# Gated cross-attention and a ternary feed-forward on one core: the queues' order within a tile laid out anew

### What does this kernel compute?

```
q_c = layernorm(x) @ W_dq;  kv_c = ctx @ W_kvc             # 96 and 64 wide
q = [q_c @ W_uq, rope(q_c @ W_qr)];  k = [kv_c @ W_uk, rope(kv_c @ W_kr)]   # 16 heads
s = q k^T * scale, only where seg-8 <= key <= seg, else -1e30
x = x + tanh(g0) * (softmax(s) @ (kv_c @ W_uv)) @ W_o
bit(u, W, b) = act_quant(rms_norm(u)) @ ternary(W).T + b   # 8-bit rows, ternary weights
h = layer_norm(gelu(silu(bit(layernorm(x), w1, b1)))) * ln_g + ln_b    # 1024 wide
x = x + tanh(g1) * bit(h, w2, b2)
```

### What does the change do?

Each engine's body is written out for the four steps, with feed-forward pieces at new places; functions over two halves are called by half, `attn_out` by quarters (`part`). The latents have a second room for odd tiles, which lies in the buffer of the folded weights. The body runs for 13 values of f with all that isn't there left out, in place of `after()`, and all tiles use the same banks. Waits are added that keep buffers apart in the new order.

```diff
-        latT = sb("latT", [P, PAIRS, P])
+        latT_room = sb("latT_room", [P, PAIRS, P])
+        latT = (latT_room, wfold[:, :, :].rearrange("p h n -> p (h n)")[:, 0:PAIRS * P].rearrange("p (j s) -> p j s", s=P))
...
-        def run_tiles(body, after):
-            for f in range(F):
+        def run_tiles(body):
+            for f in range(F + LAST_LAG + 1):
                 body(f)
-            after()
...
-            return {F - 3: bank_pair, F - 2: bank_pair, F - 1: bank_swap}.get(c, bank_ff[:, 1, :])
+            return bank_ff[:, 1, :]
...
-            return bank_swap[:, 0:D] if last_tile(c) else bank_ff[:, 0, 0:D]
+            return bank_ff[:, 0, 0:D]
...
+            def floor_h(c):
                 pool.wait_ge(h_sumsq, c + 1)
+                if c >= 1:
+                    pool.wait_ge(h_scale, c)
                 link(small(hs(MS), hs(SQ), eps1, ALU.add))
+                floor(hs, h_floor)
+            def invert_h(c):
+                link(small(hs(RRMS), hs(MS), neg_half, ALU.pow))
...
+                k, n = 0, step_no(f, 0)
+                if 1 <= n < N + 1:
+                    normalise(*behind(f, k, 1), kts)
+                if n + AHEAD < N:
+                    add_rope_step(*ahead(f, k))
...
+                if there(f, 3):
+                    floor_h(f - 3)
+                k, n = 1, step_no(f, 1)
+                if there(f, 3):
+                    invert_h(f - 3)
+                if there(f, 3):
+                    dequantise_h(f - 3)
+                if 1 <= n < N + 1:
+                    normalise(*behind(f, k, 1), kts)
+                if there(f, 2):
+                    root_h(f - 2)
+                if n + AHEAD < N:
+                    add_rope_step(*ahead(f, k))
...
+                k, n = 2, step_no(f, 2)
+                if 1 <= n < N + 1:
+                    normalise(*behind(f, k, 1), kts)
+                if n + AHEAD < N:
+                    add_rope_step(*ahead(f, k))
...
+                if there(f, 1):
+                    floor_x(f - 1)
+                if there(f, 3):
+                    add_bias(f - 3)
+                k, n = 3, step_no(f, 3)
+                if 1 <= n < N + 1:
+                    normalise(*behind(f, k, 1), kts)
+                if there(f, 1):
+                    invert_x(f - 1)
+                if there(f, 1):
+                    dequantise_x(f - 1)
+                if n + AHEAD < N:
+                    add_rope_step(*ahead(f, k))
...
+            def tanh(c, i):
+                act.wait_ge(z_done, 2 * c + i + 1)
+                nc.scalar.activation(bank_ff[:, i, :], z[:, slot(c), halves[i]], ACT.Tanh, scale=0.5).then_inc(tanh_done, 1)
...
+            def gelu(c, i):
+                act.wait_ge(silu_done, 2 * c + i + 1)
+                nc.scalar.activation(z[:, slot(c), halves[i]], z[:, slot(c), halves[i]], ACT.Gelu, scale=0.5).then_inc(gelu_done, 1)
...
-                if f > 0:
...
-                nc.scalar.copy(latT[:, 2 * k:2 * k + 2, :],
+                if f > 1:
+                    act.wait_ge(attn_ready, f - 1)
...
+                    k, n = 0, step_no(f, 0)
+                    if there(f, 2):
+                        copy_x1(f - 2)
+                    if lag + 1 <= n < N + lag + 1:
+                        copy_latT(*behind(f, k, lag + 1))
+                    if lag <= n < N + lag:
+                        copy_probT(*behind(f, k, lag), kts)
...
+                    if n < N:
                         exponentials(f, k, kts)
                         prepare(f, k)
...
+                    if there(f, 2):
+                        tanh(f - 2, 0)
+                    k, n = 1, step_no(f, 1)
+                    if lag + 1 <= n < N + lag + 1:
+                        copy_latT(*behind(f, k, lag + 1))
+                    if there(f, 2):
+                        tanh(f - 2, 1)
+                    if lag <= n < N + lag:
+                        copy_probT(*behind(f, k, lag), kts)
+                    if there(f, 2):
+                        gelu(f - 2, 0)
+                    if there(f, 2):
+                        ask_gelu()
+                    if there(f, 2):
+                        gelu(f - 2, 1)
...
+                    if n < N:
+                        exponentials(f, k, kts)
+                        prepare(f, k)
+                    k, n = 2, step_no(f, 2)
+                    if lag + 1 <= n < N + lag + 1:
+                        copy_latT(*behind(f, k, lag + 1))
+                    if lag <= n < N + lag:
+                        copy_probT(*behind(f, k, lag), kts)
...
+                    if n < N:
+                        exponentials(f, k, kts)
+                        prepare(f, k)
+                    if there(f, 3):
+                        copy_h(f - 3)
+                    k, n = 3, step_no(f, 3)
+                    if there(f, 1):
+                        centre_x(f - 1)
+                    if lag + 1 <= n < N + lag + 1:
+                        copy_latT(*behind(f, k, lag + 1))
+                    if lag <= n < N + lag:
+                        copy_probT(*behind(f, k, lag), kts)
+                    if there(f, 2):
+                        sum_squares(f - 2)
...
+                    if n < N:
+                        exponentials(f, k, kts)
+                        prepare(f, k)
...
+            def attn_out(c, part):
+                pe.wait_ge(latT_copied, c * STEPS + part + 1)
                 if c == 0:
-                    pe.wait_ge(m_copied, H // 4)
-                elif last_tile(c):
-                    pe.wait_ge(pair_turned, N)
-                elif steps[0] == 0:
-                    pe.wait_ge(silu_done, 2 * c)
-                for j in range(2 * steps[0], 2 * steps[-1] + 2):
-                    last = nc.tensor.matmul(attn_bank(c), latT[:, j, :], m_sb[:, j, :],
+                    pe.wait_ge(m_copied, STEPS)
+                if part == 0:
+                    if c >= 1:
+                        pe.wait_ge(silu_done, 2 * c - 1)
+                for j in range(2 * part, 2 * part + 2):
+                    last = nc.tensor.matmul(attn_bank(c), latT[c % 2][:, j, :], m_sb[:, j, :],
                                             start=(j == 0), stop=(j == PAIRS - 1))
-                if steps[-1] == STEPS - 1:
+                if part == STEPS - 1:
                     last.then_inc(attn_ready, 1)
...
+                    k, n = 0, step_no(f, 0)
+                    if there(f, 4):
+                        down(f - 4)
...
+                    if n < N:
+                        scores(f, k, kts)
...
+                    if there(f, 2):
+                        transpose_x(f - 2)
+                    if lag <= n < N + lag:
+                        transpose_probs(*behind(f, k, lag), kts)
+                    if n + AHEAD < N:
+                        project(*ahead(f, k))
+                    if there(f, 2):
+                        up(f - 2)
+                    if lag <= n < N + lag:
+                        values(*behind(f, k, lag), kts)
...
+                    k, n = 1, step_no(f, 1)
...
+                    if n < N:
+                        scores(f, k, kts)
...
+                    if lag <= n < N + lag:
+                        transpose_probs(*behind(f, k, lag), kts)
+                    if n + AHEAD < N:
+                        project(*ahead(f, k))
+                    if there(f, 1):
+                        attn_out(f - 1, 0)
+                    if lag <= n < N + lag:
+                        values(*behind(f, k, lag), kts)
...
+                    k, n = 2, step_no(f, 2)
+                    if there(f, 1):
+                        attn_out(f - 1, 1)
...
+                    if n < N:
+                        scores(f, k, kts)
...
+                    if lag <= n < N + lag:
+                        transpose_probs(*behind(f, k, lag), kts)
+                    if there(f, 1):
+                        attn_out(f - 1, 2)
+                    if n + AHEAD < N:
+                        project(*ahead(f, k))
+                    if there(f, 3):
+                        transpose_h(f - 3)
+                    if there(f, 1):
+                        attn_out(f - 1, 3)
+                    if lag <= n < N + lag:
+                        values(*behind(f, k, lag), kts)
...
+                    k, n = 3, step_no(f, 3)
...
+                    if n < N:
+                        scores(f, k, kts)
...
+                    if lag <= n < N + lag:
+                        transpose_probs(*behind(f, k, lag), kts)
+                    if n + AHEAD < N:
+                        project(*ahead(f, k))
+                    if lag <= n < N + lag:
+                        values(*behind(f, k, lag), kts)
...
+                    k, n = 0, step_no(f, 0)
+                    if there(f, 3):
+                        absmax_h(f - 3)
+                    if 1 <= n < N + 1:
+                        invert_sums(*behind(f, k, 1))
+                    if n < N:
                         softmax_max(f, k, kts)
```

(53 more changed lines are left out.)

326 lines of the change are left out of this document (104 added, 222 removed).

### What does the profiler show before the change?

The page is one execution under the profiler, slowest core; times in us unless marked ns, Lnnn a source line. Parts: engine busy times, 40 slices in busy tenths (PEclk is TensorE's granted clock), DMA queues, the critical chain, the costliest instruction groups (busy, mean ns, idle before and its releaser), DMA issues.

```text
span 271.0 us, 4303 instructions
## 1 busy us (share of the span) xinstructions
PE 203.3 (75%) x1352; PEld 160.1 (59%) x1352; DVE 172.0 (63%) x403; ACT 147.9 (55%) x443; POOL 149.0 (55%) x230
## 2 busy tenths in 40 slices
PE   0599789999794978697689769975997596574133
PEld 0477777778683866486468547854785474342121
DVE  1333777638477577669746974597369767517970
ACT  3211235874529646956575657565756597532611
POOL 0122775354864387577647764776477667406440
PEclk9999999999898999999979997999799999977655
DMA  6999940000000000000000000000000000000000
GB/s 123 263 289 414 410 184 1 2 0 4 0 0 2 0 2 0 2 0 0 22 0 0 11 13 0 4 17 3 2 1 19 1 2 0 19 2 16 3 21 29
DMA packets 5740, 12.76 MB, mean 47 GB/s; under 512 B 912, under 2 KB 2768, under 8 KB 5456
## 3 DMA queue, kind: packets, MB, share of 16 engines
q1 hardware_dynamic: 5056, 11.70, 12.9%
q10 hardware_dynamic: 656, 0.73, 1.3%
HBM read 11.38 MB, written 1.05 MB: 46 GB/s over the span
## 4 chain that ended last, share of the span: by engine, by line
PE 50%; DVE 24%; issue 12%; POOL 7%; ACT 4%; DMA 3%; DVEq 0%; ACTq 0%; POOLq 0%
PE bank_ff L957 12%; PE bank_pair L861 7%; PE bank_score L918 7%; DVE z L1233 4%; PE bank_lat L942 4%; DVE h L1263 4%; PE bank_swap L864 3%; PE bank_prob L930 3%; DMA wkvc<-in_wkvc 3%; POOL h_small L488 2%; DVE neg_max L1327 2%; POOL prob_room L551 2%; PE bank_score L913 2%; DVE qcat L1158 2%; DVE z L1239 2%
## 5 line engine op out<-in xcount | busy, mean ns | idle before, releaser
L551 POOL TENSOR_TENSOR prob_room<-prob_room,rsum 128x512 f32<-128x512 f32 x32 | 34.2, 1069 | 47.4 <-DVE rsum L1335 46.8
L729 ACT ACTIVATE prob_room<-bank_score,neg_max 128x128 f32<-128x128 f32 x128 | 45.4, 374 | 7.9 <-DVE neg_max L1327 7.5
L462 POOL TENSOR_TENSOR qcat<-qcat,turned 64x256 f32<-64x256 f32 x32 | 30.9, 967 | 16.9 <-DVE turned L1163 16.3
L942 PE MATMUL bank_lat<-probT_room,kvc 128*64 128x256 f32 x128 | 21.0, 406 | 25.5 <-ACT probT_room L717 25.4
L1158 DVE TENSOR_TENSOR qcat<-bank_pair,cst 128x512 f32<-128x512 f32 x32 | 21.7, 680 | 27.0 <-PE bank_swap L864 27.0
L1327 DVE TENSOR_REDUCE neg_max<-bank_score 128x4 f32<-128x512 f32 x32 | 22.0, 687 | 26.0 <-PE bank_score L918 26.0
L918 PEld LDWEIGHTS bank_score<-kcat,qcat 128*128 128x128 f32 x256 | 35.2, 199 | 2.8 <-issue 0.7
L861 PE MATMUL bank_pair<-qcT,wcat 96*128 96x128 f32 x256 | 35.1, 282 | 0.6 <-ACT qcT L612 0.6
L918 PE MATMUL bank_score<-kcat,qcat 128*128 128x128 f32 x256 | 34.9, 281 | 0.0
L861 PEld LDWEIGHTS bank_pair<-qcT,wcat 96*128 96x128 f32 x256 | 32.6, 199 | 1.9 <-issue 1.9
L957 PE MATMUL bank_ff<-m_sb,latT 128*128 128x256 f32 x112 | 33.2, 449 | 0.0
(11 more groups left out here) (146 smaller groups left out, 389.4 us busy)
## 6 DMA issues: line engine op xcount, KB each, us to landing
wmo<-in_wmo SPq DMA_DIRECT2D x4, 640.0 KB, 15.0
w_sb<-in_w SPq DMA_DIRECT2D x2, 1024.0 KB, 16.9
wfold<-in_wfold SPq DMA_DIRECT2D x4, 320.0 KB, 11.1
x_all<-in_x SPq DMA_DIRECT2D x4, 256.0 KB, 12.3
out_x<-y SPq DMA_DIRECT2D x8, 128.0 KB, 1.7
wrope<-in_wrope SPq DMA_DIRECT2D x4, 192.0 KB, 10.6
ctx_rest<-in_ctx_rest SPq DMA_DIRECT2D x2, 384.0 KB, 12.5
b_bc<-in_b SPq DMA_DIRECT2D x1, 512.0 KB, 18.1
```

The lines of the kernel that those rows point to most:

```text
L462: nc.gpsimd.tensor_tensor(odd, odd, t[0:R, :, :], ALU.add).then_inc(pair_half, 1)
L551: nc.gpsimd.tensor_tensor(p, p, rsum[:, k % 2, :].unsqueeze(2).broadcast_to([P, GROUP, kts * P]), ALU.mult).then_inc(prob_scaled, 1)
L729: last = nc.scalar.activation(prob_of(n, kts)[:, j, :], src[:, j, :], ACT.Exp, bias=neg_max[:, k % 2, j:j + 1], accum_out=esum[:, k % 2, j ...
L942: last = nc.tensor.matmul(bank_lat[o * KVC:(o + 1) * KVC, 0:2 * P].rearrange("p (j s) -> p j s", j=2), kvc1[:, kt, b, :], probT[:, k % 2, ...
```

### What were the times without the change?

| | us |
|---|---|
| median of 3 runs | 273.15 (272.98 to 273.62) |
| the profiled execution | 272.85 |
| its span | 271.0 |
| TensorE busy | 203.3 (75%) |
| VectorE busy | 172.0 (63%) |
| ScalarE busy | 147.9 (55%) |
| GpSimd busy | 149.0 (55%) |

### Faster or slower?

New time over old: 0.848, so faster.

The changed kernel takes 233.4 us (median of 3 runs: 230.05, 233.4, 233.52), the kernel before 273.15: a ratio of 0.848, with a 95% interval of 0.838 to 0.858. The forecast was 233.0, in a range of 224 to 249. The profiled execution is the one of 230.05, with a span of 228.1 and a mean granted clock of 0.945.

What follows compares the result with a forecast made beforehand. The prediction took a latency bound, made of five queues' orders, as the kernel's limit. Spans of 70.4 + 22.0 + 84.0 + 55.0 gave 231.4, with 1.85 outside 233.2 us; range 224 to 249.

Steps and rivals of the forecast that it cites:

- The bound before: Middle tile of 26.8 us: no engine fills it; TensorE waits 3.24 for ScalarE's copied probabilities, a latency bound of five queues' orders.
- The low level behind the wait: Output product behind the 3.24 wait in a middle tile: runs at low clock, 3.56 for 1.89, costing 1.67.
- my walk: Middle tile in the new order, engine by engine: TensorE alone gives 19.7 us; 21.0 taken, ends 19.7 and 24.
- the 1.30 wait: TensorE's wait for quantised x at a tile's end: goes when x's transposes move behind the next scores.
- GpSimd's stretch: GpSimd instructions lengthened beside VectorE's: 2.4 of its 17.4 us per tile; a rope addition takes 1.70 for the usual 0.72.
- Up to tile 2: Program start to tile 2's head: scores no longer wait for x, so tile 2 starts 1.9 earlier, at 70.4.
- Tile 2: 27.6 before, 22.0 forecast, with TensorE standing about 1.6 before its first output-product quarter and 0.6 before its last.
- Tile 7 and drain: From tile 7's head to the end: 65.1 before, 55.0 forecast (28.9 to the last residual, 26.1 after), ends 52 and 60.
- GpSimd as the bound: Rival, chance 0.20: GpSimd idles 2.1 on top of 20.8, making 22.9 a tile and 243 us in all.
- VectorE's pace: Rival, chance 0.12: VectorE's 18.5 of work plus waits at five handovers make 24 a tile and 248 us.
- The clock: Rival, chance 0.04: many short TensorE groups keep the clock low, up to 39.5 a tile, about 326 us.
- A moved wait that takes the gain: Rival, chance 0.02: the change only moves waits, some wait closes a ring of 26.8 a tile, 273 us.

Runs made afterwards that it cites:

- the fifth kernel: The kernel before with ScalarE's copies early, quantising h late, x's transposes behind the next scores and h's scaling early: 244.83 us, ratio 0.897.

### Why was the prediction right, point by point?

- **The bound before** held: a ring of waits through ScalarE's copy of probabilities and VectorE's long queue ahead of it. Either side of it moved alone takes half of the 6.4 us a tile (tile 6). The parts, in the order in which they were put in: copies early 3.5, quantising h late 0.6, x's transposes 0.0, h's scaling early 1.45, and 0.88 for what is left. That last part was not taken apart further; by the rows of the fifth kernel 0.72 of it is the wait for SiLU's second half. It is not the splitting of the output product that covers it, since the changed kernel with two groups has no such wait; which of the other moves does was not tried.
- **The low level behind the wait** was read in tile 5, 1.67 us. It does not come in every tile of the profile of before: a wait of 3.24 was followed by an output product of 3.17 to 3.56 in tiles 4 to 6, but of 1.99 in tile 7, and a wait of 2.85 in tile 3 by 1.99 too. So tile 3 took 25.4 us and tiles 4 to 6 took 26.9.
- **h's scaling at the tile's end** has no term of its own in my walk. I had put the 1.30 wait down to where x's transposes stand. That step alone gives a middle tile nothing, because behind it another of the same length was hidden (1.34). Moved on top of it, h's scaling takes the wait away; h's scaling by itself was not tried.
- **The walk of a tile.** Forecast 21.0 with ends of 19.7 and 24; measured 20.6 on average (82.4 by four; 84.0 was forecast). But the reason given was wrong. I took 20.8 for GpSimd and 19.7 for TensorE. Measured, TensorE is busy 20.4 of 20.5, and GpSimd 17.07; less work for GpSimd gives 0.17. TensorE's own sum was 0.8 too small. The four steps take 4.87, 5.40, 5.79 and 4.46 from mask to mask, where my walk adds up to 4.45, 5.20, 5.74 and 4.34. In the rows above, the quarter of 4 rows goes from 137.48 to 138.44, 0.96 for 0.87, and the transposes of probabilities start 0.38 after those of x (130.83 to 131.21) for 0.12: there GpSimd's normalisation ended at 131.16, so 0.26 of the 0.8 is a short wait for it after all.
- **GpSimd's stretch** is real in size (0.72 to 1.48 and 1.59), but the stretched rows fall in the time that GpSimd had free, and its total did not rise. The sign that I named, 18 or more per tile, did not come. The rule of the Trainium skill that I weighed there (GPSIMD Engine Reference, Key points) agrees with the stretched rows. What did not hold is my step from it to a full queue and a floor of 20.8: GpSimd is busy 17.07 of 20.50, and the run without the bias addition shows that its work does not set the tile.
- **Up to tile 2:** 70.4 was forecast, 65.95 came. Of the 4.45 between, 4.34 is the earlier start, which the change has no part in. Taken from tile 0's first scores, it is 41.85 after and 43.84 before, so 2.0 less, as forecast (1.9).
- **Tile 2:** 22.0 forecast, 22.4 measured. The two waits are there as walked, the first in size too, 1.65 (1.6), the second longer, 1.43 (0.6).
- **Tile 7 and drain:** 55.0 forecast, 57.35 measured. The last residual comes 29.6 after the head (28.9), and 27.75 follow it (26.1). The second is the term that was mis-sized: of the 28.2 of before I saw 2.1 saved, and it is 0.4, since x, both layers and both quantisations follow each other as they did. The fifth kernel, with the hand-made ending, takes 6.3 more there than the changed one (63.6 and 57.35), 1.6 of it before tile 7's last mask product. Running the body on is not what gives it by itself: with the tile's end in the old order the run-on body takes 62.1.
- **The second room** at nothing: right (20.50 with one room).
- **The rivals.** GpSimd as the bound, 243: no, and shown. VectorE's pace, 248: no; its busy time is 17.83 of 20.50. The clock: it did the reverse of that rival, 1.00 in every middle tile, though the work is cut into more groups; the case of the Trainium skill (TensorE: Matmul & The Clock Gate, A second HAM failure mode) does not show in any middle tile of the changed kernel. A moved wait that takes the gain: it did not occur in the whole, but x's transposes alone did just that.
- **Why 233 came out so well.** In part by luck. Middle tiles were 1.6 us shorter than forecast, tile 2 0.4 and the last stretch 2.35 longer, and these errors nearly cancel; the earlier start then puts the profiled span 3.3 under the sum. The profiled execution's time is 3.4 under the two others (233.4 and 233.52), of which there is no trace, so that they started late is likely and not shown. Beside those the sum is right within 0.5, beside the profiled one 3 too long.
- **What I told wrongly of the order.** That the maximum and the turn of step 0 stand ahead of the first product holds for both kernels. What moved on VectorE is quantising h behind SiLU, h's absmax to the next tile's head, the output to the tile's end, x's quantising ahead of the turn, h's scaling ahead of the last maximum, and the reciprocals of steps 0, 1 and 3 ahead of their maxima.

### What carries over to other kernels?

When no engine fills a stage, find the ring: the same wait can be cut at either of its engines, and the gains of the two cuts don't add up. Before counting a wait as gained, look in every queue that serves the waiting engine for a second one about as long behind it; here 1.30 for x hid 1.34 for probabilities. An ending wants its order looked at as the middle does: the same body, run on with work left out, took 62.1 us from tile 7's head with the old order at the tile's end and 57.35 with the new one.

### What did the runs show of the hardware?

TensorE's start has two courses. In the profile of before, the projection behind the first copies runs at the low level, in the changed kernel's at the high one, with the same instructions ahead of it and none of the change in them. TensorE of the kernel before:

```profile
16.82 2.05 PE L861 MATMUL bank_pair<-qcT,wcat 96*128 96x128 f32 x8 [0.56 <-ACT qcT L612]
...
28.44 0.38 PE L913 MATMUL bank_score<-mask,eye_b 128*128 128x512 bf16 x1
```

TensorE of the changed kernel:

```profile
15.97 1.13 PE L909 MATMUL bank_pair<-qcT,wcat 96*128 96x128 f32 x8 [0.56 <-ACT qcT L640]
...
24.10 0.38 PE L961 MATMUL bank_score<-mask,eye_b 128*128 128x512 bf16 x1
```

Of the 4.34 between the first scores, 0.84 is the landing of the first weights and 3.5 the clock. All profiles fall into two groups by that start, 23.5 to 24.6 us (7 of them) and 26.7 to 28.4 (7), whichever kernel it is. Runs of the changed kernel lie up to 3.5 us apart, 1.5% of its time, which fits, though a fourth execution on record took 231.64, between the two. The kernel before spreads further, from 266.25 to 276.61 over four groups of runs, more than the start explains; there its middle tiles differ too, as told above. The kernels with extra products on TensorE ahead of its first work both started early, as five of the twelve others did, so the two starts alone prove little. What speaks for the extra products is the high level from the first weights' product on, which no other profile has, and the spreads of 1.7 and 0.5 us. The Trainium skill (TensorE: Matmul & The Clock Gate, Part 1) says that the number of products at the low level at a kernel's start changes from run to run; the rows agree. It puts the cost under 1% of a typical span, and here the two starts alone are 1.5% apart.
